# Loads of residual rows, expert weights and convolution rows issued in portions over the steps of the first attention

**Trace summary.** One profiled execution on the slowest core, in us unless ns is written; L12 is line 12 of the kernel. 1 busy time (PEld: TensorE's weight loads), 2 busy tenths in 40 slices (PEclk: granted clock), 3 DMA queues, 4 the chain that ended last, 5 costly groups with the idle time before them and its releaser, 6 DMA issues.

```text
span 666.4 us, 15743 instructions
## 1 busy us (share of the span) xinstructions
PE 546.8 (82%) x5531; PEld 350.3 (53%) x5531; DVE 440.6 (66%) x1287; ACT 401.6 (60%) x857; POOL 319.0 (48%) x407
## 2 busy tenths in 40 slices
PE   4669899999996869777523689999998798999996
PEld 1334555555545845455411467787787464444443
DVE  5545876777743775388734677777779556676764
ACT  2115665767786626577561167676676466677776
POOL 7022205699945575167456766676301203433321
PEclk9857999999996569888856799999999799999997
DMA  2769413422000121322226545554450000000001
GB/s 72 144 89 256 58 28 48 51 39 33 9 2 1 32 84 52 105 63 64 80 45 84 81 63 69 69 71 60 54 59 3 1 2 1 17 17 17 21 29 32
DMA packets 48781, 35.05 MB, mean 53 GB/s; under 512 B 7616, under 2 KB 46784, under 8 KB 48704
## 3 DMA queue, kind: packets, MB, share of 16 engines
q1 hardware_dynamic: 44032, 29.44, 25.5%
q0 software_dynamic: 2048, 4.20, 2.7%
q10 hardware_dynamic: 2624, 0.41, 0.5%
HBM read 13.32 MB, written 7.34 MB: 31 GB/s over the span
## 4 chain that ended last, share of the span: by engine, by line
PE 34%; DVE 11%; issue 8%; ACT 6%; DMA 6%; POOL 3%; DVEq 1%; POOLq 0%; ACTq 0%
PE bank L1179 11%; DVE a_nmax L643 3%; DMA a_back<-y_sorted,pos 3%; PE bank L824 3%; DMA qs<-a_nmax_t 3%; PE bank L850 3%; PE bank L807 3%; PE bank L1703 2%; PE bank L1723 2%; DVE e_th L1522 2%; ACT e_h_half L1588 1%; PE bank L1189 1%; PE bank L923 1%; PE bank L1776 1%; PE bank L1204 1%
## 5 line engine op out<-in xcount | busy, mean ns | idle before, releaser
L643 DVE TENSOR_REDUCE a_nmax<-bank 128x4 f32<-128x384 f32 (+1 forms) x256 | 151.6, 616 | 73.1 <-PE bank L804 42.9
L532 ACT ACTIVATE a_prob<-bank 128x512 f32<-128x512 f32 x256 | 148.1, 599 | 76.0 <-PE bank L824 38.9
L1179 PE MATMUL bank<-qs 128*128 128x512 f32 x192 | 89.5, 602 | 5.1 <-ACT qs L1156 5.1
L850 PE MATMUL bank<-a_prob,a_vs 128*32 128x128 f32 (+1 forms) x1536 | 69.8, 315 | 0.5 <-ACT a_o_t L532 0.5
L807 PE MATMUL bank<-a_ks,qs 127*128 127x128 f16 x512 | 47.7, 228 | 17.3 <-DVE a_nmax L643 16.9
L299 POOL TENSOR_TENSOR a_wide<-a_mv,eps 128x4 f32<-128x4 f32 x16 | 3.2, 200 | 114.5 <-DVE a_mv L291 114.5
L1179 PEld LDWEIGHTS bank<-qs 128*128 128x128 f32 x192 | 34.0, 190 | 37.5 <-issue 30.6
L850 PEld LDWEIGHTS bank<-a_prob,a_vs 128*32 128x32 f32 x1536 | 40.4, 111 | 22.9 <-issue 13.6
L804 PE MATMUL bank<-a_ks,qs 127*64 127x96 f16 x1024 | 40.2, 222 | 13.1 <-DVE a_nmax L643 6.9
L1019 POOL TENSOR_SCALAR a_ks<-a_ks 128x512 f32<-128x512 f32 x32 | 19.6, 614 | 62.0 <-ACT a_ks L1133 61.5
L807 PEld LDWEIGHTS bank<-a_ks,qs 127*128 127x128 f16 x512 | 33.2, 101 | 28.3 <-DVE a_nmax L643 26.1
(11 more groups left out here) (240 smaller groups left out, 1269.7 us busy)
## 6 DMA issues: line engine op xcount, KB each, us to landing
qs<-a_hi SPq DMA_DIRECT2D x28, 128.0 KB
qs<-a_lo SPq DMA_DIRECT2D x28, 128.0 KB
e_h_in<-h_sorted SPq DMA_DIRECT2D x40, 64.0 KB, 1.8
y_sorted<-e_y SPq DMA_DIRECT2D x10, 256.0 KB, 2.3
x_res<-in_x SPq DMA_DIRECT2D x8, 256.0 KB, 6.3
a_ctx_tok<-in_ctx SPq DMA_DIRECT2D x8, 256.0 KB, 8.9
a_ks<-a_hi SPq DMA_DIRECT2D x16, 128.0 KB
a_ks<-a_lo SPq DMA_DIRECT2D x16, 128.0 KB
```

What stands on the lines that cost most here:

```text
L532: return f.activation(out, in_, func, **more)
L643: v.tensor_reduce(nmax[t % 2][:, 4 * u:4 * u + 4], src, AX.X, ALU.max, negate=True).then_inc(maxed, 1)
L850: last = mm.matmul(weighted_out[VM * u:VM * u + VM, S * i:S * i + WIDE], values[:, pv % GB, h if layer == 1 else c, :], probs[:, h:h + WID ...
L1179: mm.matmul(tile, self.xp[g % 2][:, t % GB, tap:tap + S], self.taps[:, tap, :], start=tap == 0, stop=False)
```

**Timings so far.**

- median of 3 runs: 669.97 us (668.21 to 670.12)
- the profiled execution's own time: 668.15 us
- its span: 666.4 us
- mean granted TensorE clock: 0.894

**Computes.**

```python
def reference(x, ctx_1024, ...):
    x = x + _L0_xattn_ref(_layernorm(x), ctx_1024, w_q, w_kv, w_o)          # 16 heads of 8, window 32
    x = x + _L0_ffn_ref(_layernorm(x), shared_w1, shared_w2, expert_w1, expert_w2, router_w, gamma, beta)
    x = x + _L1_xattn_ref(_layernorm(x), ctx_1024, ctx_1024, Wq, bq, Wk, bk, Wv, bv, Wo, bo)
    x = x + _L1_ffn_ref(_layernorm(x), w1, conv_w, conv_b, w2)
    return x

def _L0_xattn_ref(q, kv, w_q, w_kv, w_o):
    qh = (q @ w_q).reshape(B, L, H, hd).transpose(0, 2, 1, 3)
    k, v = jnp.split(kv @ w_kv, 2, axis=-1)          # one key and value head for all 16
    o = _band_attention(qh, k, v, 32)
    return o.transpose(0, 2, 1, 3).reshape(B, L, D) @ w_o

def _bit_quant(W):                                   # expert and shared weights
    scale = jnp.clip(jnp.mean(jnp.abs(W), axis=-1, keepdims=True), 1e-05, None)
    return jnp.clip(jnp.round(W / scale), -1.0, 1.0) * scale
```

**Modification.** The six loads of residual rows (256 KB each) that were issued together at step 4 are issued one group every fourth step, at steps 4, 8, ..., 24, each behind a wait for an earlier group's turned rows, on two semaphores. VectorE waits for the one group that it normalises, in place of all six. The nine small loads move from step 4 to step 5. The expert weights, loaded at step 7 in six loads, are loaded in portions at steps 8 to 12: w1e in two halves, w2e in two halves, then the other four. The convolution's rows go out in four loads at steps 28, 30, 32 and 34. The sums of the expert weights start at step 14 in place of 13, and the ternary steps are shifted to match.

```diff
--- before.py
+++ after.py
@@ -143,8 +143,8 @@
 
 
 BANDS_MADE, IDENTITY_MADE, NORM_MADE = 12, 14, 16
-REST_STEP, FFN_STEP, SMALL_STEP, SUM_STEP = 4, 7, 9, 13
-TERNARY_AT = (22, 24, 25, 26, 28, 29, 30, 32, 33, 34, 36)
+REST_STEP, FFN_STEP, SMALL_STEP, SUM_STEP, CONV_STEP = 5, 8, 9, 14, 28
+TERNARY_AT = (24, 25, 26, 28, 29, 30, 32, 33, 34, 36, 37)
 SCALE_STEP = SUM_STEP + (CHUNKS + 1) // 2
 PROJECT_STEP, INVERT_STEP = SCALE_STEP + 1, SCALE_STEP + 2
 
@@ -198,17 +198,31 @@
     assert step.n == LATE_MADE
 
 
-def load_ffn_weights(m, a, p, sp, w_nat):
-
-    for dst, src in ((w_nat[:, W1E:W1S, :], a["w1e"].rearrange("e (f p) d -> p (e f) d", p=P)),
-                     (w_nat[:, W1S:W2E, :], a["w1s"].rearrange("(f p) d -> p f d", p=P)),
-                     (w_nat[:, W2E:W2S, :].rearrange("p (e f) d -> p e (f d)", e=E), a["w2e"].rearrange("e p f -> p e f")),
-                     (w_nat[:, W2S:W1C, :].rearrange("p f d -> p (f d)"), a["w2s"]),
-                     (w_nat[:, W1C:W2C, :], a["w1c"].rearrange("(f p) d -> p f d", p=P)),
-                     (w_nat[:, W2C:NW, :].rearrange("p f d -> p (f d)"), a["w2c"])):
-        sp.dma_start(dst, src).then_inc(p.ffn_in, 16)
-    sp.dma_start(m.cw[:, :, :].rearrange("p k f -> p (k f)"), a["cw"].to_broadcast([P, 3 * CF])).then_inc(p.conv_in, 16)
-    sp.dma_start(m.cb[:, :], a["cb"].to_broadcast([P, CF])).then_inc(p.conv_in, 16)
+def load_ffn_weights(m, a, p, sp, w_nat, k):
+
+    half = E // 2
+    if k in (0, 1):
+        e0 = half * k
+        sp.dma_start(w_nat[:, W1E + FB * e0:W1E + FB * (e0 + half), :], a["w1e"][e0:e0 + half].rearrange("e (f p) d -> p (e f) d", p=P)
+                     ).then_inc(p.ffn_in, 16)
+    if k in (2, 3):
+        e0 = half * (k - 2)
+        sp.dma_start(w_nat[:, W2E + FB * e0:W2E + FB * (e0 + half), :].rearrange("p (e f) d -> p e (f d)", e=half),
+                     a["w2e"][e0:e0 + half].rearrange("e p f -> p e f")).then_inc(p.ffn_in, 16)
+    if k == 4:
+        for dst, src in ((w_nat[:, W1S:W2E, :], a["w1s"].rearrange("(f p) d -> p f d", p=P)),
+                         (w_nat[:, W2S:W1C, :].rearrange("p f d -> p (f d)"), a["w2s"]),
+                         (w_nat[:, W1C:W2C, :], a["w1c"].rearrange("(f p) d -> p f d", p=P)),
+                         (w_nat[:, W2C:NW, :].rearrange("p f d -> p (f d)"), a["w2c"])):
+            sp.dma_start(dst, src).then_inc(p.ffn_in, 16)
+
+
+def load_conv_rows(m, a, p, sp, k):
+
+    if k < 3:
+        sp.dma_start(m.cw[:, k, :], a["cw"][:, CF * k:CF * k + CF].to_broadcast([P, CF])).then_inc(p.conv_in, 16)
+    else:
+        sp.dma_start(m.cb[:, :], a["cb"].to_broadcast([P, CF])).then_inc(p.conv_in, 16)
 
 
 def weight_scales(nc, m, dve, p, abs_sum, inv, part_sums):
@@ -436,9 +450,6 @@
                 if layer == 0 and step == 0:
                     sp.dma_start(m.x[:, GB:2 * GB, :], a["x"][GB:2 * GB].rearrange("b p d -> p b d")).then_inc(p.x_second, 16)
                 if layer == 0 and step == REST_STEP:
-                    for g in range(2, NG):
-                        sp.dma_start(m.x[:, GB * g:GB * g + GB, :], a["x"][GB * g:GB * g + GB].rearrange("b p d -> p b d")
-                                     ).then_inc(m.x_in, 16)
                     for dst, src in ((m.wq[1], a["wq1"]), (m.wk[1], a["wk1"]), (m.wv[1], a["wv1"]), (m.wo[1], a["wo1"]),
                                      (m.rw, a["rw"]), (m.qkb, a["bqk"]), (m.gb, a["gb"]), (m.bv, a["bv"])):
                         sp.dma_start(dst[:, :], src).then_inc(p.small_in, 16)
@@ -462,8 +473,15 @@
                     for part, landed in ((slice(0, S), q_first), (slice(S, GT), q_in[i])) if g == FIRST else ((slice(0, GT), q_in[i]),):
                         for term in range(TERMS):
                             sp.dma_start(qs[i][DH * term:DH * term + DH, :, part], (hi, hi, lo, lo)[term][:, 0, part]).then_inc(landed, 16)
-                if layer == 0 and step == FFN_STEP:
-                    load_ffn_weights(m, a, p, sp, w_nat)
+                if layer == 0 and step % GB == 0 and 2 <= step // GB + 1 < NG:
+                    g = step // GB + 1
+                    sp.wait_ge(turned_x, g - 1)
+                    sp.dma_start(m.x[:, GB * g:GB * g + GB, :], a["x"][GB * g:GB * g + GB].rearrange("b p d -> p b d")
+                                 ).then_inc(m.x_in[g % 2], 16)
+                if layer == 0 and 0 <= step - FFN_STEP < 5:
+                    load_ffn_weights(m, a, p, sp, w_nat, step - FFN_STEP)
+                if layer == 0 and 0 <= step - CONV_STEP < 8 and (step - CONV_STEP) % 2 == 0:
+                    load_conv_rows(m, a, p, sp, (step - CONV_STEP) // 2)
             if layer == 1:
                 conv.sync(sp)
 
@@ -732,8 +750,8 @@
                         dve.wait_ge(combined, g - NG + 1)
                     elif g == 1:
                         dve.wait_ge(p.x_second, 16)
-                    elif g == 2:
-                        dve.wait_ge(m.x_in, 16 * (NG - 2))
+                    elif g >= 2:
+                        dve.wait_ge(m.x_in[g % 2], 16 * (g // 2))
                     norm_stats(nc, dve, norm, g, rows(g))
                 if layer == 0 and step == 0:
                     dve.wait_ge(p.first_in, 4 * 16)
@@ -746,7 +764,7 @@
                         v.tensor_scalar(t[:, :], t[:, :], SPLIT, None, ALU.mult)
                 w = 2 * (step - SUM_STEP)
                 if layer == 0 and 0 <= w < CHUNKS:
-                    dve.wait_ge(p.ffn_in, 6 * 16)
+                    dve.wait_ge(p.ffn_in, 8 * 16)
                     for c in range(w, min(w + 2, CHUNKS)):
                         v.tensor_reduce(abs_sum[:, GB * c:GB * c + GB], w_nat[:, GB * c:GB * c + GB, :], AX.X, ALU.add,
                                         apply_absolute_value=True).then_inc(p.summed, 1)
@@ -1072,7 +1090,7 @@
         v, m, p, k = self.nc.vector, self.m, self.p, self.k
         if step == 0:
             dve.wait_ge(k.by_key, 4 * (B + ROOM_FREE[0]))
-            dve.wait_ge(p.conv_in, 2 * 16)
+            dve.wait_ge(p.conv_in, 4 * 16)
         g = self.group_at(step, 0)
         if g is not None:
             dve.wait_ge(k.o_added, B + GB * g + GB)
@@ -1824,7 +1842,7 @@
         m = Memory()
         m.bank = [st.enter_context(nc.psum_tensor(f"bank{i}", [P, 512], F32)) for i in range(8)]
         m.x = sb("x_res", [P, B, D])
-        m.x_in = sem("x_in")
+        m.x_in = [sem(f"x_in{i}") for i in range(2)]
         p = Prepared(sem)
 
         m.wq = [sb("wq0", [D, D]), sb("wq1", [D, D])]
```

**Estimate beforehand.** While the first attention fills its pipeline, transfers set the end, through three stops. Taking back 1.6, 2.3 and 2.2 us gives 6.1 us, less 0.5 us for the portions, net 5.6 us: 664.2 us, between 660.0 and 668.3 us.

**After the run.** Run time went down by 0.98%.

The changed kernel takes 663.97 us (median of 20 executions, 662.03 to 668.7) against 670.43 us (median of 20, 667.89 to 674.04) for the kernel before: a ratio of 0.9902, 95% interval 0.9886 to 0.9917, faster by about 6.5 us. The forecast was 664.2 us.

A forecast was written before the change was run, and what follows sets the result against it.

The forecast's parts named there:

- First term: Step 7: TensorE waits 2.1 us for the first group's last query rows, beside 1.5 MB of residual rows; 1.6 us won.
- Second term: Step 8: TensorE waits 2.75 us for VectorE, which waited 2.8 us for all six residual groups; 2.3 us won.
- Third term: Step 10: TensorE waits 2.7 us, group 1's key and query rows being issued late behind the burst; 2.2 us won.
- the 7.2 us in which SyncE could issue nothing: SyncE's blocked issue time hid behind the third stop, at step 10, and was counted for nothing more.
- The charge of 0.5 us for the portions: Steps 8 to 34: spread portions meet later groups' context, key and query loads; 0.5 us taken off the gain.
- the second half of what the prediction named as the way to a slower kernel: VectorE waits for expert weights issued at step 12, summed from step 14; slower case about 673 us, slower chance 0.07.
- The other half: Each of six later groups has one load landing 1.5 us late behind a portion; slower case about 673 us.
- the lead passes to the end: First attention: TensorE's later slices are at nine tenths, so a microsecond won in the fill should pass to the end.

**Why the prediction was right, and where its terms were not.**

The time forecast was 664.2 us, the measured one 663.97 us. The cause named, residual loads that stand ahead of what the next steps need, is the one that the runs show; the sum came out through errors that cancel, so that it came within 0.3 us is luck. The lead over the kernel before was 9.5 us at step 14 of the attention, not 6.1, and 5.9 us at its end, near the 5.6 us of the forecast only because more was lost on the way than was charged. The three-run median of 669.97 us less 5.6 us gives 664.4 us; the forecast says 664.2.

**Main cause.** SyncE issues loads in program order. The burst of six residual loads held it for 6.6 us, so group 1's key rows were issued from 36.1 us and its last query rows until 41.8 us; step 10 needs them and started at 50.3 us. With the change they are issued 7.5 us earlier (the forecast said some 6), and step 10 starts 7.3 us earlier. It was SyncE's issue time, not bytes still on the way: the last residual rows had landed by 34.8 us, before the first key rows were issued. With the six residual loads put back together at step 4 and everything else of the change kept, the ratio to the kernel before was 0.9990 (0.9965 to 1.0016), so the gain was gone; with the expert and convolution loads put back into a burst and the residual loads left in portions it was 0.9889 (0.9862 to 0.9916), so the gain stayed. With the burst at step 4 and VectorE waiting for its own group alone, step 10 started at 49.95 us; with only the place of five of the six residual loads changed from there, to one burst right behind the query rows, it started at 42.6 us: it is the place of the burst in the program, not its size, that cost the 7 to 8 us there.

**First term, 1.6 us for the wait for the first group's query rows at step 7: wrong, it is 0.** The prediction held that these rows share the engines with 1.5 MB of residual rows. They were issued before the burst, and step 7 started at 29.67 us before and at 29.71 us after. The loads issued behind these rows on the same queue did not slow them. With 1.25 MB right behind group 1's query rows, step 10 had no stop either. The Trainium skill says in "DMA: Bandwidth & Descriptors", section "Queues, rings and completion order", that each engine takes the descriptors of a ring in order; both traces fit this, with 29.67 and 29.71 us.

**Second term, 2.3 us for VectorE's wait for all six groups: right on the path of step 8, worth nothing alone.** Step 8 came 2.8 us earlier. But with the burst kept and only this wait narrowed to one group, step 10 still started at 49.95 us, TensorE's stop there grew to 7.4 us, and the ratio was 0.9985 (0.9959 to 1.0011). The wait hid behind the landing of the query rows. Nor would the earlier issue alone have given 7.3 us: the start of step 10 at 50.3 us less its stop of 2.7 us is 47.6 us (46.1 us by the run with the burst put back, whose clock was full), an estimate of when TensorE would have got there with VectorE's wait kept; no run keeps that wait with the rows issued early. So the two stops may be added for a change that removes the causes of both, as this one does, but neither is the price of its part alone. Step 10 cannot start before the rows land either: their last issue at 34.2 us and the 8.5 us from last issue to start that the three kernels with a stop there show give 42.7 us, an estimate, just ahead of the 43.0 us measured.

**Third term, 2.2 us at step 10: too small.** From the start of step 9 to that of step 10 it took 8.45 us before and 4.00 us after, so 4.45 us were won. The stop shown was 2.7 us, and all of it went. Most of the other 1.7 us is the clock. Before, TensorE did the query projection of that step in 1.92 us and the value projections in 1.71 us at a granted clock of 0.50; after, in 1.02 and 1.06 us at full clock. But this is not a gain in the change's name alone: with the residual burst put back at step 4, these projections also took 1.02 and 1.06 us, and the stop was 3.8 us in place of 2.7. A stop that is set by a landing is longer where the work ahead of it is faster, and the forecast took its size from an execution with slow work.

**Nothing for the 7.2 us in which SyncE could issue nothing behind the expert weights: right.** With the expert weights in portions and the residual burst back the ratio was 0.9990; with the expert weights in a burst and the residual loads in portions it was 0.9889.

**The charge of 0.5 us for the portions: too small by far.** The lead was 9.5 us at step 14, 5.6 at step 15 and 7.0 at step 16. VectorE waited 2.2 us for the last expert load, issued at step 12 and wanted at step 14, and TensorE 2.3 us for VectorE, with a granted clock of 0.67 in the 5 us from 70 us on. This is the second half of what the prediction named as the way to a slower kernel; it happened, once, at 2.5 us net. With the sums moved one step on, the lead at the end of the attention was 7.3 us in place of 5.9. The other half, a load that lands late behind a portion, appeared once and small: at step 34 TensorE waited 0.7 us for a small DMA of maxima behind three of the convolution's loads, and the lead fell from 6.4 to 5.9 us. For key, query and residual rows of later groups TensorE shows no such wait after step 16; the 0.6 us by which the lead moved between steps 16 and 24 are unexplained.

**That the lead passes to the end: right by the medians, in part by the traces.** The lead was 6.4 us from step 24 to 33 and 5.9 us when the expert stage began. The medians are 6.5 us apart; the two profiled executions end only 4.0 us apart, and what took the other 1.9 us is open. No wait of TensorE's for GpSimd's ternary work, moved by one to two steps, shows in the attention.

**What to carry to other kernels.**

Where one queue issues loads in program order, price a burst by what stands behind it: take the last issue of what the next steps need, add its landing time, and compare with the start of the step that uses it. Shorten a stop ahead of such a step alone, and the idle time moves to the step that waits for the transfer (here 7.4 us, at a ratio of 0.9985); it counts only together with an earlier transfer. When loads are moved back, look at once at the step that first uses the last of them, as this change gave 2.5 of its 9.5 us back there. And portions that are spread over steps of the program can still go out together, as three of the four convolution loads did here.

**What the runs showed of the hardware.**

- Loads issued behind others of one queue left those ahead in time: with 1.25 MB right behind the query rows step 10 started at 42.63 us, with one 256 KB context load, one 256 KB residual load and 512 KB of w1e in that place at 43.01 us, both without a stop. Where there was a stop, the start came 8.51 us after the last issue with 1 MB of w1e behind the rows, and 8.48 and 8.50 us with half of it.
- The issue itself can hold SyncE: six residual loads of 256 KB took 6.6 us, where one alone took 0.46 us, and one load of 128 KB behind the 1 MB of w1e took 7.2 us.
- A stop of 7.4 us on TensorE was followed by a stretch at a granted clock of 0.50, where it had been 0.98 before: behind a late transfer the work is slower as well.
- Two executions with nearly the same starts up to step 9 had a granted clock of 0.50 and 1.00 from 44 to 46 us.
- In four kernels a stop at a step that needs query rows bore no DMA as releaser ("issue", 2.7 to 7.4 us), though it ended 8.2 to 8.5 us after their last issue in all four.
